# Embedding stage of a multi-layer model kernel: text rows and bias combined ahead, PSUM evicted by ScalarE, loads by contraction block

**Profile.** How to read it: one execution, slowest core, us unless ns; L and a number is a source line. 1 busy time by engine, 2 the same in 40 slices (tenths; PEclk the granted TensorE clock), 3 DMA queues, 4 the chain that set the end, 5 groups by cost and what they waited for, 6 DMA issues and landing times. The chain is left out here.

```text
span 1224.1 us, 17924 instructions
## 1 busy us (share of the span) xinstructions
PE 1003.5 (82%) x5433; PEld 787.1 (64%) x5434; DVE 720.9 (59%) x1565; ACT 572.8 (47%) x888; POOL 500.7 (41%) x408
## 2 busy tenths in 40 slices
PE   6959976994477695899999999856618999999996
PEld 2537754663244364677777777645518999999986
DVE  1565874553799442677777777553446655566441
ACT  1427982212577332566666666412405444445540
POOL 7020005441000243556556556211036877777563
PEclk9969997997699698899999999876558999999998
DMA  9400000000000014543443543011232543344322
GB/s 327 143 0 1 0 0 1 0 1 0 1 0 0 1 52 83 64 71 50 73 69 47 77 66 50 1 65 51 78 106 72 117 106 61 88 109 109 89 25 25
DMA packets 49693, 69.79 MB, mean 57 GB/s; under 512 B 10235, under 2 KB 41877, under 8 KB 47221
## 3 DMA queue, kind: packets, MB, share of 16 engines
q1 hardware_dynamic: 39542, 55.03, 19.7%
q0 software_dynamic: 10112, 14.27, 6.9%
HBM read 56.26 MB, written 13.01 MB: 57 GB/s over the span
## 5 line engine op out<-in xcount | busy, mean ns | idle before, releaser
L1248 PE MATMUL ps<-s_exp_and_cauchy,s_value_blocks 128*128 128x282 f32 x576 | 161.8, 418 | 3.3 <-issue 3.3
L1216 POOL TENSOR_TENSOR s_value_blocks<-s_values,s_head_sum 128x1024 f32<-128x1024 f32 x32 | 75.6, 2363 | 132.5 <-PE ps L1280 127.4
L1861 ACT ACTIVATE s_hidden<-ps 128x360 f32<-128x360 f32 x128 | 60.5, 473 | 146.1 <-PE ps L1727 144.2
L1248 PEld LDWEIGHTS ps<-s_exp_and_cauchy,s_value_blocks 128*128 128x128 f32 x576 | 104.3, 193 | 26.6 <-issue 3.9
L1966 POOL DMA_INDIRECT out_dram<-s_out,s_out_row x48 | 85.2, 1775 | 65.3 <-DVE s_out L1926 56.9
L1727 PE MATMUL ps<-s_w_high,s_hidden_low 128*120 128x256 f32 x384 | 107.7, 280 | 0.0
L1727 PE MATMUL ps<-s_w_low,s_hidden_high 128*120 128x256 f32 x384 | 107.5, 280 | 0.0
L1727 PE MATMUL ps<-s_w_high,s_hidden_high 128*120 128x256 f32 x384 | 107.3, 279 | 0.0
L1727 PE MATMUL ps<-s_xT_high,expert_w_high 128*128 128x360 f32 x256 | 90.5, 354 | 11.4 <-ACT s_hidden_high L1862 10.1
L1771 DVE TENSOR_TENSOR s_hidden_low<-s_hidden,s_hidden_high 128x360 fp32r<-128x360 f32 x64 | 66.6, 1041 | 48.4 <-ACT s_hidden_high L1862 48.4
L1771 POOL TENSOR_TENSOR s_hidden_low<-s_hidden,s_hidden_high 128x360 fp32r<-128x360 f32 x64 | 82.3, 1287 | 22.2 <-ACT s_hidden_high L1862 21.3
(11 more groups left out here) (301 smaller groups left out, 2393.6 us busy)
## 6 DMA issues: line engine op xcount, KB each, us to landing
s_values<-values SPq DMA_DIRECT2D x128, 128.0 KB, 3.9
expert_w<-in_w_dram SPq DMA_DIRECT2D x8, 1024.0 KB, 5.4
s_w<-in_w_dram SPq DMA_DIRECT2D x8, 1024.0 KB, 5.2
patches<-in_patches_dram SPq DMA_DIRECT2D x2, 1536.0 KB, 14.5
values<-s_v SPq DMA_DIRECT2D x6, 384.0 KB, 2.5
token_rows<-s_x SPq DMA_DIRECT2D x6, 384.0 KB, 2.7
out_dram<-H SPq DMA_DIRECT2D x6, 384.0 KB
s_values<-values SPq DMA_DIRECT2D x128, 16.0 KB, 3.9
```

Of the source, the lines that this page charges most:

```text
L1216: nc.gpsimd.tensor_tensor(vb[:, n, 0:NKC - 1, :], v8[:, slot, 0:NKC - 1, cols], same_head, ALU.mult).then_inc(vb_ready, 1)
L1248: nc.tensor.matmul(o_pw, vb[:, n, j, :], pw[:, n, j, :], start=(j == 0), stop=(j == NKC - 1), skip_group_check=True)
L1861: nc.scalar.activation(hid[:, r % RING, :], ps[:, 2 + r % 2, 0:HC], ACT.Silu)
```

**Old kernel.**

| what | value |
|---|---|
| time, median of 3 runs | 1223.43 us (1223.15 to 1224.14) |
| the profiled execution: its time, its span | 1225.85 us, 1224.1 us |
| busy over the whole span: PE, DVE, ACT, POOL | 82%, 59%, 47%, 41% |
| first matmul of the first product (L230), ended wait for | 10.91 us, the patches |
| pitch of the weight loads of L230, 11.93 to 17.05 us, and after 17.50 us | 0.85 us, 0.43 us |
| first Silu (L257), with the table load ahead of it | 20.78 us, 1.28 us |
| last Silu (L257) starts | 34.86 us, 0.69 us long |
| last matmuls of the second product (L247) start | 65.53 us, 0.69 us long |
| last statistics of the stage (L291) start | 67.96 us, 0.31 us long |
| granted TensorE clock in 35 to 66, 66 to 82, 82 to 95, 95 to 105 us | 1.00, 0.57, 0.50, 0.97 |
| data moved by DMA in 11 to 17 and 17 to 35 us | 338 and 349 GB/s, DMA engines busy 1.04 and 1.02 |
| GpSimd addition of 128x256 f32 (L603, a later stage) | 724 ns |
| ScalarE, 128x360 f32 out of PSUM (L1861) | 473 ns |

**Task.**

```python
patches = _patchify(x, 16)                                   # 16 images, 64 patches, 768 values
h = jax.nn.silu(jnp.einsum('blk,kd->bld', patches, W1) + b1)
h = jnp.einsum('bld,de->ble', h, W2) + b2                    # image rows, 256 wide
h = jnp.concatenate([h, jnp.take(weight, x_txt, axis=0)], axis=1)   # 77 text rows behind each image
h = h + attn0(layernorm(h)); h = h + ternary_ffn(layernorm(h))      # the layers behind
h = h + attn1(layernorm(h)); h = h + experts(layernorm(h))
# ternary_ffn quantises its three weights: scale = 1 / max(mean|w|, 1e-5); clip(round(w * scale), -1, 1)
```

**Change tried.** The bias matmul is gone. ScalarE first writes the bias times an image mask into a new tile `added`; VectorE adds the gathered text times its mask to it; ScalarE copies each PSUM tile to `H`, and GpSimd adds `added` to `H`. The bias is now one of the broadcast rows, and the loads of the first product go by contraction block (128 of 768), with the matmul loop following them. The masks, the rows and the three ternary weights are now loaded ahead of `w2`; the other weights only once the last ternary weight is there. ScalarE's absolute sums stand ahead of the Silu. VectorE's clipping and rounding stand behind the last tile's statistics.

```diff
         @block.sync
-            sp.dma_start(k.vecs[:], dram["vecs"]).then_inc(vecs_in, 16)
-            sp.dma_start(w1[:], dram["tok_W1"]).then_inc(patches_in[0], 16)
-            for n in range(2):
-                sp.dma_start(patches[:, :, 512 * n:512 * n + 512],
-                             dram["patches"][:, :, 512 * n:512 * n + 512]).then_inc(patches_in[n], 16)
-            sp.dma_start(w2[:], dram["tok_W2"]).then_inc(small_in, 16)
...
+            for q in range(KP):
+                sp.dma_start(w1[:, q, :], dram["tok_W1"][:, q, :]).then_inc(chunk_in[q], 16)
+                sp.dma_start(patches[:, q, :], dram["patches"][:, q, :]).then_inc(chunk_in[q], 16)
+                if q == 0:
+                    sp.dma_start(k.vecs[:], dram["vecs"]).then_inc(vecs_in, 16)
+                    sp.dma_start(masks[:], dram["row_masks"]).then_inc(masks_in, 16)
+                    sp.dma_start(k.rows[:], dram["rows"]).then_inc(rows_in, 16)
+            for n, name in enumerate(FFN_WEIGHTS):
+                sp.dma_start(wf[name][:], dram[name].rearrange("p a b -> p (a b)")).then_inc(ffn_in[n], 16)
+            sp.dma_start(w2[:], dram["tok_W2"]).then_inc(w2_in, 16)
...
+            sp.wait_ge(ffn_in[2], 16)
             for name in WEIGHTS:
-                sp.dma_start(k.weights[name][:], dram[name]).then_inc(k.weights_in, 16)
+                if name not in LATE:
+                    sp.dma_start(k.weights[name][:], dram[name]).then_inc(k.weights_in, 16)
+            for name in LATE:
+                sp.dma_start(k.weights[name][:], dram[name]).then_inc(k.late_in, 16)

         @block.gpsimd
...
+            for t in range(NT):
+                pool.wait_ge(addends, t + 1)
+                pool.wait_ge(emb_out, t + 1)
+                nc.gpsimd.tensor_tensor(k.H[:, t, :], k.H[:, t, :], added[:, t, :], ALU.add).then_inc(whole, 1)

         @block.tensor
-            for n in range(2):
-                pe.wait_ge(patches_in[n], 16 * (2 - n))
-                for m in range(DM):
-                    for q in range(KP):
+            for q in range(KP):
+                pe.wait_ge(chunk_in[q], 32)
+                for n in range(2):
+                    for m in range(DM):
                         last = nc.tensor.matmul(ps[:, 2 * n + m, :], w1[:, q, m * P:m * P + P],
                                                 patches[:, q, 512 * n:512 * n + 512],
                                                 start=(q == 0), stop=(q == KP - 1))
-            pe.wait_ge(hid_out, 2 * DM)
-            pe.wait_ge(small_in, 64)
+            pe.wait_ge(hid_out, DM)
+            pe.wait_ge(w2_in, 16)
             for t in range(NT):
+                if t == 8:
+                    pe.wait_ge(hid_out, 2 * DM)
...
-                nc.tensor.matmul(out, imask[:, t * P:t * P + P], b2[:], start=False, stop=True).then_inc(emb, 1)

         @block.scalar
+            for t in range(NT):
+                nc.scalar.activation(added[:, t, :], k.row("tok_b2"), ACT.Copy, scale=of_image[:, t:t + 1]).then_inc(biased, 1)
+            for n, name in enumerate(FFN_WEIGHTS):
+                act.wait_ge(ffn_in[n], 16)
+                if n:
+                    act.wait_ge(summed, n)
+                nc.scalar.activation(junk[:], wf[name][:], ACT.Abs, accum_out=asum[:, n:n + 1]).then_inc(summed, 1)
             act.wait_ge(vecs_in, 16)
             act.wait_ge(cleared, 1)
             for n in range(2):
... (Silu as before; the sums and scalings behind it are taken out)
+            for t in range(NT):
+                act.wait_ge(emb, t + 1)
+                nc.scalar.activation(k.H[:, t, :], ps[:, 4 + t % 4, 0:D], ACT.Copy).then_inc(emb_out, 1)
+                if t in (11, 13, 15):
+                    n = (t - 11) // 2
+                    act.wait_ge(inv_mean, 1)
+                    nc.scalar.activation(wf[FFN_WEIGHTS[n]][:], wf[FFN_WEIGHTS[n]][:], ACT.Copy,
+                                         scale=wrec[:, n:n + 1]).then_inc(scaled, 1)

         @block.vector
...
-                dve.wait_ge(emb, t + 1)
-                nc.vector.scalar_tensor_tensor(k.H[:, t, :], rows[:, t, :], tmask[:, t:t + 1], ps[:, 4 + t % 4, 0:D],
-                                               ALU.mult, ALU.add).then_inc(emb_out, 1)
+                nc.vector.scalar_tensor_tensor(added[:, t, :], text[:, t, :], of_text[:, t:t + 1], added[:, t, :],
+                                               ALU.mult, ALU.add).then_inc(addends, 1)
...
+            for n in range(NCH):
+                for t in range(TC * n, TC * n + TC):
+                    dve.wait_ge(whole, t + 1)
+                    st_steps(nc.vector.bn_stats(st[:, t, :], k.H[:, t, :]))
+                st_steps.wait()
+                for t in range(TC * n, TC * n + TC):
+                    nc.vector.bn_aggr(k.meanvar[:, t, :], st[:, t, :])
...
-                if t in (9, 11, 13):
...
+            for n, name in enumerate(FFN_WEIGHTS):
+                dve.wait_ge(scaled, n + 1)
+                s(nc.vector.tensor_scalar(wf[name][:], wf[name][:], 1.0, -1.0, ALU.min, ALU.max))
+                s.wait()
+                nc.vector.tensor_scalar(k.wq[name][:].rearrange("p a b -> p (a b)"), wf[name][:], MAGIC, MAGIC,
+                                        ALU.add, ALU.subtract)
```

More of the change, by code:

```diff
@@ L66 @@
 NV = sum(n for _, n in VEC.values())
-ROWS = ("out_b", "f2_b", "bv", "bo", "ln_w", "ln_b")
+ROWS = ("tok_b2", "out_b", "f2_b", "bv", "bo", "ln_w", "ln_b")
 FFN_WEIGHTS = ("w_gate", "w_up", "w_down")
@@ L171, in embed @@
         w2 = k.sb(c, "tok_w2", [P, DM, D])
-        b2 = k.sb(c, "tok_b2", [1, D])
-        imask = k.sb(c, "image_mask", [1, NP])
-        tmask = k.sb(c, "text_mask", [P, NT])
+        masks = k.sb(c, "row_masks", [P, 2, NT])
         tok = k.sb(c, "token_ids", [P, NT], I32)
         h1 = k.sb(c, "h1", [P, DM, NP])
-        rows = k.sb(c, "text_rows", [P, NT, D])
-        vecs_in, small_in = k.sem("vecs_in"), k.sem("tok_small_in")
-        patches_in = [k.sem(f"patches_in{n}") for n in range(2)]
+        text = k.sb(c, "text_rows", [P, NT, D])
+        added = k.sb(c, "added_rows", [P, NT, D])
+        vecs_in, masks_in, rows_in, w2_in = k.sem("vecs_in"), k.sem("masks_in"), k.sem("rows_in"), k.sem("tok_w2_in")
+        chunk_in = [k.sem(f"chunk_in{q}") for q in range(KP)]
         tok_in, gathered = k.sem("tok_in"), [k.sem(f"gathered{n}") for n in range(NCH)]
@@ L182, in embed @@
         emb, emb_out, half = k.sem("emb_ready"), k.sem("emb_out"), k.sem("half_bias")
+        biased, addends, whole = k.sem("biased_rows"), k.sem("addends"), k.sem("whole_rows")
         wf = {n: k.sb(c, n + "_f32", [P, DM * INNER]) for n in FFN_WEIGHTS}
@@ L192, in embed @@
         block = c.enter_context(nc.Block())
+        of_text, of_image = masks[:, 0, :], masks[:, 1, :]
         @block.sync
         def _(sp):
-            sp.dma_start(k.vecs[:], dram["vecs"]).then_inc(vecs_in, 16)
-            sp.dma_start(w1[:], dram["tok_W1"]).then_inc(patches_in[0], 16)
-            for n in range(2):
-                sp.dma_start(patches[:, :, 512 * n:512 * n + 512],
-                             dram["patches"][:, :, 512 * n:512 * n + 512]).then_inc(patches_in[n], 16)
-            sp.dma_start(w2[:], dram["tok_W2"]).then_inc(small_in, 16)
-            sp.dma_start(b2[:], dram["tok_b2"]).then_inc(small_in, 16)
-            sp.dma_start(imask[:], dram["imask"]).then_inc(small_in, 16)
-            sp.dma_start(tmask[:], dram["tmask"]).then_inc(small_in, 16)
+            for q in range(KP):
[8 more added lines that the diff above has]
+            sp.dma_start(w2[:], dram["tok_W2"]).then_inc(w2_in, 16)
             sp.dma_start(k.ident[:], dram["ident"]).then_inc(k.const_in, 16)
             sp.dma_start(k.triu[:], dram["triu"]).then_inc(k.const_in, 16)
-            sp.dma_start(k.rows[:], dram["rows"]).then_inc(k.const_in, 16)
-            for n, name in enumerate(FFN_WEIGHTS):
-                sp.dma_start(wf[name][:], dram[name].rearrange("p a b -> p (a b)")).then_inc(ffn_in[n], 16)
+            sp.wait_ge(ffn_in[2], 16)
             for name in WEIGHTS:
-                sp.dma_start(k.weights[name][:], dram[name]).then_inc(k.weights_in, 16)
+                if name not in LATE:
+                    sp.dma_start(k.weights[name][:], dram[name]).then_inc(k.weights_in, 16)
+            for name in LATE:
+                sp.dma_start(k.weights[name][:], dram[name]).then_inc(k.late_in, 16)
         @block.gpsimd
@@ L220, in _ @@
                 nc.gpsimd.indirect_dma_start(
-                    rows[:, t, :], None, dram["table"],
+                    text[:, t, :], None, dram["table"],
                     bass.IndirectOffsetOnAxis(ap=tok[:, t:t + 1], axis=0)).then_inc(gathered[t // TC], 16)
+            for t in range(NT):
+                pool.wait_ge(addends, t + 1)
+                pool.wait_ge(emb_out, t + 1)
+                nc.gpsimd.tensor_tensor(k.H[:, t, :], k.H[:, t, :], added[:, t, :], ALU.add).then_inc(whole, 1)
```

(59 more changed lines are left out.)

**Outcome.** Run time stayed within half a per cent, up by 0.32%.

| kernel | median | range | ratio to the kernel before, 95% interval |
|---|---|---|---|
| before | 1223.15 us (7 runs) | 1221.09 to 1224.71 | |
| changed | 1227.54 us (7 runs) | 1225.93 to 1230.52 | 1.0032 [1.0021, 1.0043] |

The changed kernel is 0.32% slower, 4.4 us between the medians.

The account below looks back on a forecast made before the run. TensorE was taken as the limit up to the norm stage's start at 69.27 us; -10.1 + 1.1 + 3 + 7.3 + 0.3 = +1.6 us gave 1224.8 us, range 1220.5 to 1229.

Parts of the forecast that it names:

- the likeliest case: Whole kernel: time within 0.2% of the kernel before, chance 0.46, against faster 0.17 and slower 0.37.
- The tail of 7.3 us: End of the stretch before the norm stage: VectorE's clipping and rounding, now behind the last statistics, adds 7.3 us.
- That gain is lost: First product ends near 29 instead of 35 us, but the second starts near 36.7, 1.1 later than before.
- the landing of w_down: Ahead of the second product: w_down, before at 35.2 us, should land at 32 to 34.
- perhaps: Between w_down's landing and the second product: a possible table load of 1.3 us, beside sum 1.9 and two Silus 1.4.
- 0.56 x 18 = 10.1 us: Second product: removing the bias matmuls takes 0.56 us from each of 18 tiles, 10.1 us of TensorE's path.
- six instructions of 0.28 us: Second product before the change: a tile's pitch of 1.69 us is six instructions of 0.28 us, two of them removed.
- I count 3 us: Start of the second product: TensorE, idle some 8 us, comes out at a lower clock, which costs 3 us.
- 3 x 2.45 = 7.3 us: Behind the last statistics, ahead of the barrier: clipping and rounding add 7.3 us of VectorE.
- Gives back about 0.3: End of the second product: the longer tail through ScalarE and GpSimd costs about 0.3 us.
- With nothing changed behind the stage: From the norm stage on: nothing changes, so the sum of +1.6 us holds for the whole kernel.

**Why the prediction was right, with three wrong sizes in its sum.**

**The outcome.** Forecast were 1224.8 us, 1.6 slower than before, with a range of 1220.5 to 1229, and slower at 0.37 against 0.46 for no change. Measured were 1227.54 us, 0.32% slower [0.21%, 0.43%]. The range held; the likeliest case, no measurable change, did not: the difference is clear of its interval. The tail of 7.3 us that the forecast had added was there; that the rest of the sum came near is luck, as told below.

**The main cause.** The removed matmuls shortened the second product by 12.1 us, and more than that was added on both sides of it in the same chain. Ahead of it: the four Silus stand behind the absolute sum of the last ternary weight, w_down, which is summed only once it is loaded, so the product starts at 42.21 instead of 35.60 us (+6.6). Behind it: VectorE's clipping and rounding of all three weights (+7.2), the last tiles' longer way through ScalarE, with its scalings in between, and GpSimd (+2.6), and 0.5 at the barrier. The sum is +4.74 us at the start of the norm stage, the first work behind the stage (69.27 us before, 74.01 after). The Silus alone put back ahead of the sums gave 1222.77 us, 0.9985 of the kernel before [0.9976, 0.9995]; the rounding alone put back between the statistics gave 1225.57 us, 1.0004 [0.9991, 1.0018]; the Silus and the whole preparation of the ternary weights (sums over partitions, scalings, rounding) put back gave 1220.45 us, 0.9972 [0.9959, 0.9986]. Both are costs of their own. Putting the Silus back makes up for more than the whole loss by one edit (0.47%); of the 10.2 us behind the product, putting the rounding back returned 3.9 (31.80 us from the product's start to the norm stage became 27.94): the third weight's pair, 2.4 us, still came behind the last statistics, and these ended 0.9 us later, with VectorE's rounding among them and GpSimd's additions slowed beside it (0.72 to as much as 1.71 us).

**"That gain is lost": right, but the late start was put too small.** The first product did start at 5.26 us and end at 29.3, as forecast, and none of it arrived. The step that failed is the landing of w_down, put at 32 to 34 us because nothing but the second product's weights w2 and constants is issued behind it. It landed at 37.6. What the forecast counted behind it, the sum, a table load and two Silus, 4.6 us in all, was right (37.6 to 42.21), so the whole error of 5.5 us in the start (36.7 against 42.21) is the landing: 36.7 implies 32.1. The records of its landing have 16 parts: half were there by 31.9 us, the slowest at 37.6; before, half by 31.9 too, and the slowest at 35.2, though it was issued 2.0 us later there. The wait is for the slowest part. Why that part came so late is not shown. The trace agrees with the Trainium skill, "DMA: Bandwidth & Descriptors", in its section on why a DMA increments its semaphore by 16, which says that each of the engines used adds one to the semaphore as its own data lands. The DMA of the changed kernel from 28 to 38 us (40 slices of 0.25 us) shows the thinning:

```profile
DMA  9999989899898999889797533222120100000000
GB/s 328 442 344 344 410 311 352 336 385 402 270 371 279 354 307 295 217 268 316 260 359 260 191 131 137 76 88 82 64 76 35 55 33 33 33 0 25 25 20 23
```

Seven executions with these three weights in the same order had the last of them at 35.2 to 37.6 us, so that up to 2.4 us of the 6.6 may be chance; none of them was within 32 to 34. The rest is not chance: 2.0 us for the sum, 1.28 for a table load behind it, and the Silus. The table load had been a "perhaps"; with the first ACTIVATE now a Copy, the trace has one load at 9.04 us and a second ahead of the Silu. "ScalarE: Activation LUTs" of the Trainium skill, in its section on what a table load costs, gives about 1283 ns for it; both loads here show 1283. The 1380 ns of draining that it adds to each switch do not show: the Silu starts 1.29 us after its load does (39.60 to 40.89).

**"0.56 x 18 = 10.1 us": too small by 4.7.** A tile's pitch fell from 1.685 to 0.865 us, 14.8 us over 18 tiles at the full clock. The step that failed is "six instructions of 0.28 us": this spreads the pitch evenly over the six. The four that are left take 0.216 us each, so the two of the bias matmul took 0.82 together, nearly as much as the four. The timeline of the kernel before shows where; PEld is the weight load:

```profile
37.29 0.73 PEld L246 LDWEIGHTS ps<-tok_w,h 128*128 128x128 f32 x4 [0.33 <-issue]
...
38.35 0.29 PEld L247 LDWEIGHTS ps<-tok_b,image_mask 1*128 1x128 f32 x2 [0.33 <-issue]
...
38.97 0.73 PEld L246 LDWEIGHTS ps<-tok_w,h 128*128 128x128 f32 x4 [0.33 <-issue]
```

and that of the changed kernel:

```profile
52.69 7.64 PEld L255 LDWEIGHTS ps<-tok_w,h 128*128 128x128 f32 x36
```

Before, the weight loads stop for 0.33 us ("issue": they wait for nothing that the profile shows) ahead of each bias matmul and again behind it; after, 36 loads run without such a gap. With a one-row matmul put back into the changed kernel a tile took 3.15 instead of 1.70 us at 1.2 GHz, 1.45 more for two instructions, where two of the others take 0.85. That it is the switch between the shapes that costs is read from the gaps; it was not measured by itself.

**"I count 3 us" for the clock: right.** It was 2.5 us (10.53 against 8.02 for the two halves of the product), after an idle time of 13 us instead of 8.

**"3 x 2.45 = 7.3 us" of rounding: right, 7.17. "Gives back about 0.3": too small by 2.3.** From the last matmul to the end of the last statistics it took 4.62 us instead of 2.05. ScalarE keeps up with the pitch for its copies alone (388 ns each), but not with 2.0 us of scaling behind tiles 11, 13 and 15 as well: its last eviction ends at 63.28 us, 2.5 behind the last matmul, where VectorE's had been 0.6 behind it. That is about 2.0 of the 2.6 us; the rest is GpSimd's addition in the chain. The forecast named ScalarE's copy and left its three scalings out of the account of the same stretch. This is read from the timeline: with the scalings moved four tiles forward together with the rounding, no more came back than with the rounding alone (28.09 against 27.94 us from the product's start to the norm stage), as GpSimd's slowed additions and VectorE then ended the stage.

**So the sum came near by two errors that cancel:** the start was put 5.5 us too early (+1.1 against +6.6) and the product 5.0 us too long (-10.1 + 3 against -12.1). What remained is the tail, 10.2 us where 7.6 had been counted, and with it the step from +1.6 to +4.7.

**"With nothing changed behind the stage": right for the work, not for the time.** A shift of a few us is not carried through unchanged: 0.9 of the 4.74 us were back by 98 us, and each profiled execution then gains or loses up to 3.4 us wherever the granted clock falls or does not fall. With w2 loaded ahead of the ternary weights and the Silus ahead of the sums, the norm stage started 2.3 us earlier than with the Silus' place alone, and the median moved by 0.5 us, which is within its noise.

**What to carry to other kernels.**

Before moving a wait for a late load ahead of work that others need, see what stands behind it in that engine's order: here the sums stood there for a total that TensorE formed 13 us after the last of them, and the Silus behind them held TensorE. Count a load as there when its slowest part is (5.7 us behind the middle one here), and count a removed instruction by what the pitch is without it (0.82 us a tile here), not by an even share of the pitch (0.56). When work is taken off the limiting engine, look at whoever has to follow at the new pitch: each item of that engine in the stretch counts, and what is pushed behind the last tile is paid in full (7.2 us here), though putting it back among the tiles returns less where it slows another engine.

**What the runs showed of the hardware.**

- TensorE stayed at 1.2 GHz for 57 us of nearly gapless work (56.69 us busy of 57.00, granted clock 0.50) when each tile was four instructions of 128 rows and two of one row and the stretch began at the lower clock. The same mixture held 2.4 GHz (1.00 from 35 to 60 us) in the kernel before, where it began at the higher one; and in the changed kernel, without the one-row matmuls, the product also began at the lower clock, yet the granted clock was 0.99 from 47 to 61 us. The run at 1.2 GHz is one execution, and why the clock doesn't rise is open. With so small a matmul added, the kernel took 1264.5 instead of 1227.5 us. The Trainium skill, "TensorE: Matmul & The Clock Gate", in its part on the clock gate, has the lower rate for an idle array and the full one for a busy array; this run doesn't agree.
- GpSimd's 128x256 addition took 0.72 us alone and up to 1.71 beside VectorE's clipping and rounding (128x2048), of which the rounding went from 1.23 to 1.64 us. Beside VectorE's statistics neither changed (0.72 and 0.43 us). The Trainium skill, "GPSIMD Engine Reference", in its section on specifications, has the two engines share their way to SBUF, with contention for some of VectorE's instructions; the numbers agree that it depends on VectorE's instruction; which kinds suffer by the page's rule was not tested.
- The 16 parts of one 1 MB load landed 7.5 us apart (30.1 to 37.6 us); in the kernel before, those of the same load 4.1 us apart (31.1 to 35.2).
